# Attention outputs kept transposed and divided by batch, heads' roots moved from GpSimd to ScalarE and VectorE

### What is the reference?

```python
# cross-attention, then self-attention; float32 in and out
out = softmax(q @ k.T / sqrt(16)) @ v        # per head
x = x + heads_joined(out) @ W_o.T + b_o
h = rms(layernorm(x), n1_w)
q = rms(heads(h @ wq.T), qn_w)               # per head of 16: q * rsqrt(mean(q*q) + eps) * qn_w
k = rms(heads(h @ wk.T), kn_w)
ao = heads_joined(softmax(causal(q @ k.T * 16 ** -0.5)) @ v) @ wo.T
...
```

### What does the change do?

Both attentions now store the transposed outputs with their denominators, undivided; `natural` is gone from TensorE and VectorE. The next stage loads outputs and denominators by batch (the latter repeated over 16 partitions by the load), and VectorE inverts and multiplies the whole batch, 128x1024 words each, ahead of the output projection, which needs no transposes any more. The heads' roots are ScalarE's square root of all 128 columns, and VectorE's reciprocal with one Newton step, in place of two powers on GpSimd. The keys' weight is folded into the queries' at setup, so the keys are not multiplied by one.

```diff
-            qn = c["row_c"][:, 5 * D:6 * D]
+            qn, kn = c["row_c"][:, 5 * D:6 * D], c["row_c"][:, 6 * D:7 * D]
...
-            dve.tensor_scalar(qn, qn, DK ** -0.5, None, ALU.mult).then_inc(dve_setup, 1)
+            dve.scalar_tensor_tensor(qn, qn, DK ** -0.5, kn, ALU.mult, ALU.mult).then_inc(dve_setup, 1)
...
# cross_phase (self_phase alike)
-            def natural(mr, groups):
-                pe.wait_ge(pv_copied, groups + 1)
-                bank = mr.acquire()
-                for tt in range(TT):
-                    last = tr(bank[:, tt * P:(tt + 1) * P], o_t[:, tt * P:(tt + 1) * P], ident_f)
-                last.then_inc(m_sems[0], 1)
...
-                act.activation(o_t[:], pv, ACT.Copy).then_inc(pv_copied, 1)
+                act.activation(o_t[:, g % 2], pv, ACT.Copy).then_inc(pv_copied, 1)
...
-            def natural(v, mr, slot):
-                bank = mr.take().rearrange("p (t h c) -> p t h c", t=TT, h=HG)
-                v(dve.reciprocal(rden[:], bank[:, :, :, DK]))
-                dve.tensor_tensor(o_nat[:, slot], bank[:, :, :, 0:DK],
-                                  rden[:].unsqueeze(3).to_broadcast([P, TT, HG, DK]), ALU.mult).then_inc(m_sems[1], 1)
...
+def load_outputs(sp, outputs, first, o_raw, den, sem):
+    for g in range(NG):
+        rows, kt = slice(g % 2 * HG * DK, (g % 2 + 1) * HG * DK), g // 2
+        of_head = outputs[first + g].rearrange("(h r) n -> h r n", r=2 * DK)
+        sp.dma_start(o_raw[rows, kt, :], of_head[:, 0:DK, :]).then_inc(sem, 16)
+        sp.dma_start(den[rows, kt, :], of_head[:, DK:DK + 1, :].to_broadcast([HG, DK, S])).then_inc(sem, 16)
+
+def divide_outputs(v, dve, o_raw, den, ready):
+    v(dve.reciprocal(den, den))
+    dve.tensor_tensor(o_raw, o_raw, den, ALU.mult).then_inc(ready, 1)
...
# self_inputs_phase
-                head_root(b, 1, k_out)
                 if left > 0:
                     root(b + 1, rms_in, rms_out, rms_ms[:], rms_rs[:], half[:, 0:TT])
-                head_root(b, 0, q_out)
...
-            def attention_transposed(sr, b):
-                pe.wait_ge(in_dma, INPUTS * b + INPUTS)
-                transposed(sr, o_nat)
-            def project_out(sr, mr, copied):
-                sr.wait_released(copied)
-                project(mr, m_sems[0], o_natT, wo, D)
+            def project_out(mr, b):
+                pe.wait_ge(o_ready, b + 1)
+                project(mr, m_sems[0], o_raw, wo, D)
...
+            def head_root(b):
+                act.wait_ge(head_in, b + 1)
+                act.activation(head_rs[:], head_ms[:], ACT.Sqrt).then_inc(head_out, 1)
...
+            def head_roots(v, b):
+                dve.wait_ge(head_out, b + 1)
+                v(dve.reciprocal(head_rs[:], head_rs[:]))
+                v(dve.scalar_tensor_tensor(head_t[:], head_rs[:], -0.5, head_rs[:], ALU.mult, ALU.mult))
+                v(dve.tensor_tensor(head_t[:], head_t[:], head_ms[:], ALU.mult))
+                v(dve.scalar_tensor_tensor(head_rs[:], head_t[:], 1.5, head_rs[:], ALU.add, ALU.mult))
...
             def rows_of_batch(v, mr, b, u, left, uses):
+                if left > 1:
+                    outputs(v, b + 2)
                 if left > 0:
                     rows_xn(v, b + 1)
                     rows_nat(v, b + 1)
-                dve.wait_ge(k_out, b + 1)
+                head_roots(v, b)
                 head_norm(v, u, 1, keys_ready)
                 if left > 1:
                     rows_x1(v, mr, b + 2)
...
# expert_phase
                 down(mr, u, 0)
                 if more:
-                    attention_transposed(mr)
+                    outputs(v, b + 1)
```

More of the change, by code:

```diff
@@ L113, in take, with skip @@
         return self.banks[(self.n - 1) % len(self.banks)]
+    def skip(self):
+        self.n += 1
     def wait_released(self, n):
@@ L763, in _ @@
                         load_attention(sp, scr["o"], x, 0, inputs)
[L764 to L768, removed]
+                    sp.wait_ge(pv_copied, b * NG + (g + 1))
+                    sp.dma_start(scr["o"][b * NG + g], o_t[:, g % 2]).then_inc(o_stored[g % 2], 16)
                     if b < B - 1:
@@ L1110, in stack_of_two @@
     return last
+LOAD_OUTPUTS = 16 * 2 * NG
+def load_outputs(sp, outputs, first, o_raw, den, sem):
[7 more added lines that the diff above has]
+    dve.tensor_tensor(o_raw, o_raw, den, ALU.mult).then_inc(ready, 1)
 def load_attention(sp, attention, x, b, inputs):
-    x_in, o_nat, in_dma = inputs
+    x_in, o_raw, den, in_dma = inputs
     sp.dma_start(x_in, x[b]).then_inc(in_dma, 16)
-    for g in range(NG):
-        sp.dma_start(o_nat[:, :, g * HG * DK:(g + 1) * HG * DK],
-                     attention[b * NG + (g + 1)].rearrange("p t h c -> p t (h c)")).then_inc(in_dma, 16)
+    load_outputs(sp, attention, b * NG + 1, o_raw, den, in_dma)
 def self_inputs_phase(nc, sems, banks, consts, kept, inputs, experts, x, w_self, gate_t, ffn_w, scr):
@@ L1130, in self_inputs_phase @@
     M_U, S_U = 2 * TT + 2 * PAIRS // BY_DVE, 2 * KT + TT + 2 * (PAIRS - PAIRS // BY_DVE)
-    M_FIRST, S_FIRST = 3 * TT, 3 * KT + TT
-    INPUTS = 16 * (1 + NG)
+    M_FIRST, S_FIRST = 3 * TT, 2 * KT + TT
+    INPUTS = 16 + LOAD_OUTPUTS
     M_ENDING = (M_FIRST + (B - 2) * M_U, M_FIRST + (B - 1) * M_U - TT)
-    S_ENDING = (S_FIRST + (B - 2) * S_U, S_FIRST + (B - 1) * S_U - KT)
+    S_ENDING = (S_FIRST + (B - 2) * S_U, S_FIRST + (B - 1) * S_U)
     with ExitStack() as ctx:
@@ L1140, in self_inputs_phase @@
         ident_f, ident_b, half, row_c = (consts[n] for n in ("identf", "identb", "half", "row_c"))
-        bo, n1w, qkw = row_c[:, 2 * D:3 * D], row_c[:, 3 * D:4 * D], row_c[:, 5 * D:7 * D]
+        bo, n1w, qkw = row_c[:, 2 * D:3 * D], row_c[:, 3 * D:4 * D], row_c[:, 5 * D:6 * D]
         wo, wqkv = kept["wo"], kept["wqkv"]
-        x_in, o_nat, in_dma = inputs
-        o_natT = sb("o_natT", [P, KT, S])
+        x_in, o_raw, den, in_dma = inputs
         x1, xn = sb("x1", [P, TT, D]), sb("xn", [P, TT, D])
@@ L1153, in self_inputs_phase @@
         ln_ms, ln_rs, rms_ms, rms_rs = (sb(n, [P, TT]) for n in ("ln_ms", "ln_rs", "rms_ms", "rms_rs"))
-        head_ms, head_rs = sb("head_ms", [P, TT, 2, H]), sb("head_rs", [P, TT, 2, H])
-        setup = sem("setup")
+        head_ms, head_rs, head_t = (sb(n, [P, TT * 2 * H]) for n in ("head_ms", "head_rs", "head_t"))
+        setup, o_ready = sem("setup"), sem("o_ready")
         x1_stored, xn_stored = sem("x1_stored"), sem("xn_stored")
@@ L1160, in self_inputs_phase @@
         x1_ready, xn_ready, nat_ready = sem("x1_ready"), sem("xn_ready"), sem("nat_ready")
-        ln_in, ln_out, rms_in, rms_out, head_in, k_out, q_out = (
-            sem(n) for n in ("ln_in", "ln_out", "rms_in", "rms_out", "head_in", "k_out", "q_out"))
+        ln_in, ln_out, rms_in, rms_out, head_in, head_out = (
+            sem(n) for n in ("ln_in", "ln_out", "rms_in", "rms_out", "head_in", "head_out"))
         keys_ready, queries_ready = sem("keys_ready"), sem("queries_ready")
@@ L1282, in transposed @@
                         last = tr(bank[:, tt * P:(tt + 1) * P], src[:, tt, kt * P:(kt + 1) * P], ident_f)
-                    last.then_inc(s_sems[0], 1)
+                    last.then_inc(s_sems[0], 2)
+                    sr.skip()
             def project(ring, full, src, w, width):
@@ L1353, in _, with rows_copies, copies @@
             act.sem_inc(s_sems[1], N_S)
-            def copies(sr, dst, n, width=S):
+            def rows_copies(sr):
+                for kt in range(KT):
+                    bank = sr.take()
+                    sr.skip()
+                    act.activation(natT[:, kt, :], bank, ACT.Copy).then_inc(s_sems[1], 2)
+            def copies(sr, dst, n):
                 for i in range(n):
                     bank = sr.take()
-                    act.activation(dst[:, i, 0:width], bank[:, 0:width], ACT.Copy).then_inc(s_sems[1], 1)
+                    act.activation(dst[:, i, :], bank, ACT.Copy).then_inc(s_sems[1], 1)
             def stacks(sr, dst):
@@ L1366, in stacks @@
                             .then_inc(s_sems[1], 1)
+            def head_root(b):
+                act.wait_ge(head_in, b + 1)
+                act.activation(head_rs[:], head_ms[:], ACT.Sqrt).then_inc(head_out, 1)
             sr = Ring(act, m.s_banks, s_sems, S_U, 0)
-            copies(sr, o_natT, KT)
-            copies(sr, natT, KT)
+            rows_copies(sr)
             copies(sr, qk_slots[:, 0], TT)
-            copies(sr, o_natT, KT)
+            head_root(0)
             def split_of_batch(sr, b, u, left):
-                if left > 1:
-                    copies(sr, o_natT, KT)
                 if left > 0:
-                    copies(sr, natT, KT)
+                    rows_copies(sr)
                 act.wait_ge(keys_ready, b + 1)
@@ L1389, in split_of_batch @@
                 stacks(sr, k_stack)
+                if left > 0:
+                    head_root(b + 1)
                 act.wait_ge(q_stored, 16 * b + 16)
@@ L1406, in _, with outputs @@
```

(121 more changed lines are left out.)

112 lines of the change are left out of this document (39 added, 73 removed).

### What does the profiler show before the change?

The page is one execution under the profiler, slowest core; times in us unless marked ns, Lnnn a source line. Parts: engine busy times, 40 slices in busy tenths (PEclk is TensorE's granted clock), DMA queues, the critical chain, the costliest instruction groups (busy, mean ns, idle before and its releaser), DMA issues. The chain is left out here.

```text
span 3086.1 us, 50035 instructions
## 1 busy us (share of the span) xinstructions
PE 2688.6 (87%) x16582; PEld 1572.1 (51%) x16582; DVE 2038.5 (66%) x4877; ACT 1757.6 (57%) x3180; POOL 320.0 (10%) x144
## 2 busy tenths in 40 slices
PE   5888799999999999999956774688887899999999
PEld 4666433333333333333335553344444788888887
DVE  3455788999888889999337774778776433333332
ACT  3554178888778888888817766556554222222222
POOL 2111100000000000000027675200000000000000
PEclk9999599999999999999968887799999899999999
DMA  5878913333333333332035433333333000000000
GB/s 211 321 286 310 257 40 68 70 76 64 61 62 62 62 62 71 69 75 47 4 121 170 134 130 123 93 80 85 79 81 97 21 28 28 27 28 27 27 4 11
DMA packets 113718, 283.30 MB, mean 92 GB/s; under 512 B 43843, under 2 KB 70515, under 8 KB 109555
## 3 DMA queue, kind: packets, MB, share of 16 engines
q1 hardware_dynamic: 108531, 266.23, 31.9%
q0 software_dynamic: 5008, 14.96, 1.5%
HBM read 165.30 MB, written 113.34 MB: 90 GB/s over the span
## 5 line engine op out<-in xcount | busy, mean ns | idle before, releaser
L1042 DVE TENSOR_REDUCE cross_mx<-psum 128x1 f32<-128x512 f32 x1536 | 960.4, 684 | 93.8 <-PE psum L840 78.6
L1018 ACT ACTIVATE cross_probs<-psum 128x512 f32<-128x512 f32 (+1 forms) x1664 | 860.8, 604 | 208.0 <-PE psum L855 206.3
L855 PE MATMUL psum<-cross_q_stack,cross_k_stack 50*128 50x512 f32 (+1 forms) x1248 | 493.7, 458 | 42.7 <-ACT cross_probs L1018 38.1
L840 PE MATMUL psum<-cross_k_stack,cross_q_stack 50*128 50x512 f32 (+1 forms) x1536 | 503.9, 418 | 0.4 <-DVE cross_mx L1042 0.4
L855 PEld LDWEIGHTS psum<-cross_q_stack,cross_k_stack 50*128 50x128 f32 (+1 forms) x1248 | 205.4, 181 | 460.9 <-ACT cross_probs L1018 392.9
L2045 ACT ACTIVATE expert_h<-psum 128x512 f32<-128x512 f32 x192 | 114.9, 599 | 444.5 <-PE psum L1971 444.4
L892 PE MATMUL psum<-cross_probs,cross_v_aug 128*17 128x512 f32 (+1 forms) x2496 | 331.0, 602 | 0.4 <-ACT cross_probs L1018 0.4
L1766 DVE CUSTOM_DVE_ANT_0 self_junk<-psum,causal_q 128x128 bf16<-128x128 f32 (+3 forms) x534 | 244.9, 487 | 67.4 <-PE psum L1637 29.1
L1749 ACT ACTIVATE self_probs<-psum 128x256 f32<-128x256 f32 (+3 forms) x512 | 196.4, 440 | 124.6 <-PE psum L1713 122.3
L840 PEld LDWEIGHTS psum<-cross_k_stack,cross_q_stack 50*128 50x128 f32 x1536 | 238.1, 188 | 9.7 <-DVE cross_mx L1042 7.0
L1637 PE MATMUL psum<-self_k_stack,self_q_stack 96*128 96x128 bf16 (+3 forms) x534 | 167.0, 321 | 35.8 <-DMA self_vs<-scratch_vs 19.0
(11 more groups left out here) (203 smaller groups left out, 4286.8 us busy)
## 6 DMA issues: line engine op xcount, KB each, us to landing
cross_k_stack<-scratch_k SPq DMA_DIRECT2D x144, 200.2 KB, 7.3
scratch_k<-prep_k_part SPq DMA_DIRECT2D x32, 801.0 KB, 9.3
scratch_q<-prep_q_stack SPq DMA_DIRECT2D x8, 2048.0 KB, 13.3
prep_mask_b<-mask POOLq DMA_DIRECT2D x9, 1601.0 KB, 7.2
scratch_v<-prep_v_aug SPq DMA_DIRECT2D x8, 1768.0 KB, 7.2
self_k_stack<-scratch_ks SPq DMA_DIRECT2D x36, 384.0 KB, 4.2
self_q_stack<-scratch_qs SPq DMA_DIRECT2D x36, 384.0 KB, 4.8
prep_ctx_sb<-ctx_t SPq DMA_DIRECT2D x8, 1601.0 KB, 16.3
```

The source lines that it names most:

```text
L840: last = mm(out, q_stack[g][half(e), r, t * P:(t + 1) * P], k_stack[g][half(e), r, lo:lo + w], start=not masked, stop=True, skip_group_che ...
L855: mm(bank[0:r, :], k_stack[g][half(hh), hh // 2, j * P:j * P + r], q_stack[g][half(hh), hh // 2, :], start=not masked, stop=True, skip_gro ...
L1018: act.activation(probs[0:r, step % SLOTS, hh, :], bank[0:r, :], ACT.Exp).then_inc(s_sems[1], 1)
L1042: dve.tensor_reduce(mx[:, tt * HG + 2 * pair + e, c:c + 1], bank[:, 0:WIDE], AX.X, ALU.max)\
```

### How long did it take before?

| stage (us from the span's start) | PE busy | DVE busy | ACT busy | POOL busy | granted PE clock |
|---|---|---|---|---|---|
| 0 to 325, preparing | 261.19 | 156.58 | 147.65 | 56.88 | 0.96 |
| 325 to 1560, cross-attention | 1158.17 | 1042.19 | 959.64 | 5.10 | 0.96 |
| 1560 to 1925, self inputs | 231.94 | 234.47 | 219.65 | 227.19 | 0.79 |
| 1925 to 2375, self-attention | 373.49 | 342.76 | 256.64 | 21.74 | 0.93 |
| 2375 to 3086, experts | 663.81 | 262.45 | 174.05 | 9.13 | 0.97 |

### What was expected?

The prediction gave each of four stages its own limit: self inputs +25 us, cross-attention -12 us, self-attention -18 us, experts -8 us. The sum was -13 us, from 3091.83 to 3078 us, range 3046 to 3110 us.

### Faster or slower?

The edit cost 1.4% of the run time.

The changed kernel takes 3135.3 us (median of 4 runs, 3123.55 to 3147.6), where the kernel before took 3092.01 us beside it. The ratio is 1.0136, 95% interval 1.0087 to 1.0185: slower, by about 43 us in the medians.

A forecast was written before the change was run, and what follows sets the result against it.

The forecast's parts named there:

- The size of the reciprocal: VectorE's batch division in the self inputs: about 5.8 ns per further element, an estimated 6.1 us for 1024 elements.
- The steady batch of the self inputs: Self-attention inputs: about 7.5 us of division come in, 2.9 us of waiting go; +4.6 us in each of six batches.
- The heads' roots: Self inputs: normalised rows waited 3.98 us for GpSimd's 10.55 us power; without it, only about 1 us remains.
- while VectorE has room for the division: Expert stage: eight transposes and two copies per batch leave a busy TensorE, VectorE has room to divide; -8 us.
- the divisions of the self inputs' second and third batches: Self inputs: counted within +4.6 us for each of six batches, +28 us, in a stage total of +25 us.
- some 5 us for the first batch: Self inputs: the first batch pays some 5 us more, within the stage's +25 us.
- The two attentions: Transpose, reciprocal and product go from every group: cross 0.4 us, 32 times, -12 us; self 0.55 us, 32 times, -18 us.
- The rival named beforehand: Long reciprocal 8 us or more, removed transposes only filling waits: +40 us against -15 us, 3117 us; slower 0.16.

### Why was the prediction wrong?

The forecast was 3078 us (3046 to 3110), a small gain; the kernel took 3135.3 us, ratio 1.0136. In the changed kernel VectorE inverts and multiplies each batch's attention outputs at once, ahead of the output projection, and GpSimd's powers for the heads' roots are gone. The main cause is this batch-wide division: sixteen reciprocals of 128x1024, 6.54 us each, stand on the path of two stages. With these reciprocals left out and everything else of the change kept, the kernel took 3056.64 us, where the kernel before took 3101.26 us beside it; the self inputs fell by 50.8 us and the experts by 27.6 us.

The forecast was added up to -13 us, and the two profiled runs differ by +49.4 us. Of these 62 us the experts make up 28.7, the self inputs 18.3 and the last group of cross-attention 17.1; the rest nearly cancels.

Point by point:

- **The size of the reciprocal was right.** From operations of 16 and 4 elements the prediction took 5.8 ns an element and 6.1 us for 1024; the trace shows 6.54 us, and 0.945 us for 128. That is 6.25 ns for each further element ((6543 - 945) / 896), against 1.22 us for a product of the same 1024 words. The Trainium skill, "VectorE: DVE Perf Modes", section "First, the fixed hardware budget", says that a reciprocal is done by iterative divide operations with a repeat count of 8. The trace, with 6.54 us against the product's 1.22 us, does not contradict that, and does not show the mechanism.
- **The steady batch of the self inputs was right.** VectorE does the division between the last stack copy and the normalised rows, so about 7.5 us come in and the 2.9 us wait for GpSimd goes: +4.6 us a batch was forecast, and the period went from 39.9 to 44.36 us.
- **The heads' roots were right.** The forecast took GpSimd's 10.55 us power for what the normalised rows waited for. In the kernel before with the roots and the folded weight alone, the wait fell from 3.98 to 1.12 us, the self inputs took 28.6 us less (393.2 us) and the kernel took 3064.5 us, ratio to before 0.9882. The whole change took 465.1 us there, 71.9 us more, so its other half, the division by batch with its loads, is where that stage lost.
- **First failed step: "while VectorE has room for the division", -8 us for the experts.** The forecast counted the transposes and copies that go, and put the division at nothing, as VectorE was busy for only 262 of the stage's 711 us; the order of the work was left out. The division must be done before the output projection, and what TensorE does in between is one layer of 24 matmuls. The records show 0.4 us each, but they start 0.233 us apart, so the layer is 5.6 us long, and the division 7.8 us. TensorE waited 33.9 us in eight batches for the divided outputs (2.71 us in each of seven, 14.96 us in the first), and then for VectorE's next work, which came late. The stage took 731.3 us and not 710.6: +20.7 where -8 was said. Without the reciprocals it took 703.7 us, 6.9 us less than before, so the removed transposes and copies were worth about the 8 us of the forecast.
- **Second failed step: the divisions of the self inputs' second and third batches.** The sum has some 5 us for the first batch and 4.6 us for each of six, with every batch's loads taken as landed in time. The first batch's rows came 3.8 us later after the end of cross-attention, where some 5 were said. But the step from the first batch's rows to the second's took 26.2 us more than before, where 4.6 was said: it holds two divisions, of which the sum has one, and ahead of the third batch's VectorE waited 15.8 us for its loads. The stage took 43.3 us more, where +25 was forecast. Moving the experts' weights out of the way left a wait of 12.2 us; turning the loads' outer count from four heads to sixteen rows cut it to 6.0 us and the stage by 10.8 us. With the count of four, the loads moved 101 GB/s with 0.26 of the 16 DMA engines busy; with sixteen, 268 GB/s with all of them busy. The Trainium skill, "DMA: Bandwidth & Descriptors", section "Why a DMA increments its semaphore by 16 and not by 1", says that a transfer is spread over as many engines, up to 16, as divide the slowest dimension of both sides; by that rule an estimated 4 of 16 here, and the trace's 0.26 agrees. In the kernel before, VectorE had no need of these outputs ahead of the normalised rows, and that step took 40.6 us, about as long as the others.
- **The two attentions were right.** 31 groups of cross-attention gained 10.4 us, and 31 of self-attention 16.1 us, against 12 and 18 for 32. With the roots alone, which leaves both attentions as before, they took 1128.4 and 407.1 us, against 1127.5 and 403.3 us before.
- **What goes with neither kernel.** In the profiled run after the change the last group of cross-attention took 49.8 us and not 32.7, at half the clock. The kernel with the roots alone, whose cross-attention is that of before, showed 50.5 us there, and the changed kernel without the reciprocals 32.7 us. So these 17.1 us do not go with the form of the code; whether the change makes the low clock more frequent, one profile of each kernel can't tell. Without them the profiled runs differ by 32.3 us, 1.0% of the span, which lies inside the interval of the ratio.

The rival named beforehand, slower by a reciprocal of 8 us or more with the removed transposes worth little, had the sign but neither condition: the reciprocal took 6.54 us, and the transposes gave about what was forecast. The reciprocals cost 27.6 us in the experts, where they had been thought hidden, and 50.8 us in the self inputs, where most of that was in the sum.

### What carries over to other kernels?

A division saved up for a whole batch may cost more than many small ones: 33 reciprocals of 16 elements had taken 8.2 us in cross-attention, and all that went with them there (the transposes and the products too) gained only 10.4 us, while eight reciprocals of 1024 elements stood in the way of the self inputs for 50.8 us. The load repeats each denominator over 16 partitions, so VectorE inverts each of them 16 times; inverting ahead of the repeating was not tried. Before work is put on an engine that is mostly idle, measure by starts, not by lengths of pipelined records, how much time lies between what frees its inputs and the first reader of its output, and what stands behind it in the engine's order. The loads whose source had an outer count of four kept 0.26 of the DMA engines busy, and that showed in the one step where they had no lead.

### What did the runs show of the hardware?

The last group of cross-attention, with only scores and products left for TensorE, runs at either of two clocks in otherwise like executions: granted 1.00 (2.4 GHz), with steps of 2.59 us and 32.7 us in all, or 0.52 to 0.54, nearly all of it at 1.2 GHz, with steps of 4.04 us and 48.3 to 50.5 us in all. Seven profiles showed the first twice and the second five times, under both forms of the code. At the lower clock the products of a step took 1.91 us and not 1.05, and ScalarE waited 1.90 us a step for TensorE and not some 0.52. The work of TensorE was the same at both clocks. The timeline before (the first two lines) and after the change:

```profile
1541.03 1.05 PE L892 MATMUL psum<-cross_probs,cross_v_aug 128*17 128x512 f32 x8
...
1543.62 1.05 PE L892 MATMUL psum<-cross_probs,cross_v_aug 128*17 128x512 f32 x8
...
1509.02 1.91 PE L882 MATMUL psum<-cross_probs,cross_v_aug 128*17 128x512 f32 x8
...
1511.69 2.14 ACT L1005 ACTIVATE cross_probs<-psum 128x512 f32<-128x512 f32 x4 [1.90 <-PE psum L854]
...
1513.06 1.91 PE L882 MATMUL psum<-cross_probs,cross_v_aug 128*17 128x512 f32 x8
```

Some 16 to 18 us of a single comparison can therefore come from this group alone; what selects the clock was not tried. The kernel before seems to go both ways too: of eight executions beside the experiments three had spans of 3085.8 to 3091.5 us at a mean clock of 0.941 or 0.942, and five 3098.5 to 3104.0 us at 0.934 to 0.937. They have no traces, so it is not shown that this group makes the difference.
